# Spreading the second read and split of the weights over three steps, through two staging tiles

**Trace summary.** One profiled execution on the slowest core, in us unless ns is written; L12 is line 12 of the kernel. 1 busy time (PEld: TensorE's weight loads), 2 busy tenths in 40 slices (PEclk: granted clock), 3 DMA queues, 4 the chain that ended last, 5 costly groups with the idle time before them and its releaser, 6 DMA issues. The chain is left out here.

```text
span 1291.2 us, 16429 instructions
## 1 busy us (share of the span) xinstructions
PE 1068.5 (83%) x5888; PEld 553.2 (43%) x5888; DVE 897.5 (70%) x1708; ACT 563.2 (44%) x814; POOL 322.6 (25%) x281
## 2 busy tenths in 40 slices
PE   3467876999989898898857557899999999999965
PEld 3134432443535353333222224555555555555532
DVE  5586588878877785675454534688888787888862
ACT  0114344554545454454643312455555544445441
POOL 3001012223322231222333200232223322223331
PEclk9678787998999899898969778999999999999988
DMA  6443444748475564542644341111211121122000
GB/s 193 129 139 105 123 141 128 220 133 263 123 232 187 161 176 94 153 131 75 203 155 167 99 183 46 58 66 66 78 70 65 66 82 66 65 79 86 34 17 33
DMA packets 77424, 151.56 MB, mean 117 GB/s; under 512 B 28768, under 2 KB 33504, under 8 KB 76320
## 3 DMA queue, kind: packets, MB, share of 16 engines
q1 hardware_dynamic: 59376, 95.71, 23.7%
q10 hardware_dynamic: 12096, 33.58, 7.7%
q0 software_dynamic: 5872, 21.24, 5.3%
HBM read 106.45 MB, written 44.04 MB: 117 GB/s over the span
## 5 line engine op out<-in xcount | busy, mean ns | idle before, releaser
L1055 DVE TENSOR_REDUCE NMAX<-pm 128x4 f32<-128x512 f32 x256 | 164.2, 684 | 97.1 <-PE pm L394 96.6
L720 ACT ACTIVATE PT<-ps,SCALE 128x512 f32<-128x512 f32 x256 | 161.0, 680 | 115.7 <-PE ps L394 112.7
L1478 PE MATMUL t_pa<-IT,t_XT 128*128 128x512 f16 x768 | 172.5, 381 | 1.5 <-DVE t_XT L1822 1.5
L394 PE MATMUL pm<-WU,IT 128*128 128x256 f16 x512 | 89.3, 292 | 61.2 <-DVE NMAX L1055 40.7
L394 PE MATMUL pw<-INV,W1MP 128*128 128x512 f16 x256 | 94.0, 409 | 49.1 <-DVE MSG L1086 49.1
L1731 POOL TENSOR_TENSOR t_RSTD<-t_VE,t_MHALF 128x1 f32<-128x1 f32 x48 | 33.8, 703 | 328.8 <-DVE t_VE L1776 328.8
L1478 PEld LDWEIGHTS t_pa<-IT,t_XT 128*128 128x128 f16 x768 | 75.4, 98 | 86.5 <-issue 2.0
L741 ACT ACTIVATE H<-pw,HBB,HSB 128x512 f32<-128x512 f32 x64 | 49.8, 778 | 129.1 <-PE pw L394 128.8
L394 PE MATMUL pw<-XW,W1P 128*128 128x512 f16 x384 | 99.5, 397 | 1.9 <-DVE XR L1103 1.9
L1646 ACT ACTIVATE t_XBF<-t_XB,t_NMR,t_RSTD 128x1024 bf16<-128x1024 f32 x16 | 19.8, 1240 | 170.8 <-DVE t_NMR L1780 170.8
L394 PEld LDWEIGHTS pm<-WU,IT 128*128 128x128 f16 x512 | 46.8, 101 | 110.6 <-issue 49.1
(11 more groups left out here) (262 smaller groups left out, 2098.4 us busy)
## 6 DMA issues: line engine op xcount, KB each, us to landing
head_messages<-MU SPq DMA_DIRECT2D x64, 256.0 KB, 3.2
WG<-in_ctx_t ACTq DMA_DIRECT2D x8, 1024.0 KB, 4.9
WD<-in_x ACTq DMA_DIRECT2D x8, 1024.0 KB, 6.5
q_parts<-WD SPq DMA_DIRECT2D x32, 256.0 KB, 2.8
IT<-q_parts SPq DMA_DIRECT2D x64, 128.0 KB, 3.1
XR<-in_x ACTq DMA_DIRECT2D x8, 1024.0 KB, 7.6
MSG<-head_messages SPq DMA_DIRECT2D x16, 512.0 KB
x<-XR ACTq DMA_DIRECT2D x16, 512.0 KB, 6.1
```

What stands on the lines that cost most here:

```text
L394: return nc.tensor.matmul(dst, l, r, start=first, stop=last, **kw)
L720: nc.scalar.activation(PT[:, g % 2, 2 * j + e, :], ps[e][:], ACT.Exp, scale=SCALE[:, b % 3:b % 3 + 1]).then_inc(ps_read[e], 1)
L1055: nc.vector.tensor_reduce(NMAX[:, t:t + 2, 2 * p:2 * p + 2], pm[i][:].rearrange("p (t e k) -> p t e k", t=2, k=LAND), AX_X, ALU.max, negat ...
L1478: return nc.tensor.matmul(dst, l, r, start=first, stop=last, **kw)
```

**Old kernel.**

| | before |
|---|---|
| time, median of 3 runs (lowest to highest) | 1297.92 us (1296.48 to 1298.88) |
| the profiled execution: time, span | 1292.97 us, 1291.2 us |
| busy: TensorE, VectorE, ScalarE, GpSimd | 1068.5, 897.5, 563.2, 322.6 us |
| steps 6, 7 and 8 in the trace, roughly | 555 to 619, 619 to 690, 690 to 744 us |
| TensorE busy in 555 to 619, 619 to 690, 690 to 757 us | 55.90, 51.61, 44.51 us |
| granted TensorE clock in those stretches | 0.95, 0.86, 0.87 |
| TensorE waits for the split messages, 620 to 760 us | 34.7 us in 2 waits |
| first and last high part of WG, WD, WU | 627.1, 683.2 us |
| first and last high part of IT | 697.6, 743.0 us |

**Task.**

```python
q = conv1(x, to_q_w, to_q_b)
k = conv1(source, to_k_w, to_k_b)
v = k
k = jnp.einsum('bdm,mk->bdk', k, proj_k)
v = jnp.einsum('bdm,mk->bdk', v, proj_k)
...
scores = jnp.einsum('bdhn,bdhk->bhnk', qh, kh) / DH ** 0.5
prob = jax.nn.softmax(scores, axis=-1)
msg = jnp.einsum('bhnk,bdhk->bdhn', prob, vh).reshape(b, D, N)
msg = conv1(msg, merge_w, merge_b)
h = conv1(jnp.concatenate([x, msg], axis=1), mlp_w1, mlp_b1)
h = jax.nn.relu(batch_norm(h))
return conv1(h, mlp_w2, mlp_b2)
...
x = x + jnp.tanh(g_ffn[0]) * jnp.einsum('bsd,ed->bse', _layernorm(x), identity)     # IT
...
gate_out = _quant_gemm(qg, sg, w_gate, s_wgate)                                   # WG
up_out = _quant_gemm(qu, su, w_up, s_wup)                                         # WU
out = _quant_gemm(qi, si, w_down, s_wdown)                                        # WD
```

**Modification.** The twelve lots of step 7 become eight in step 6 from beat 4 (WG, WD) and four in step 7 from beat 4 (WU); the eight of IT stay in step 8 from beat 7. The four stages become two, of the same size as a stage before: the tile of the projection (PROJ) and a tile that holds the key and query weights side by side (QKW), both free after the last projection. The first two lots are fetched at beat 1 of step 6, and each further lot after the low part two lots before it, across the borders of steps. The five small operations on the common maxima (weight_scales) go from beat 9 to beat 15 of step 5. The work of a beat that belongs to the two layers is moved into a function `layers` on each engine, which changes the order inside a few beats of VectorE (the residual of beats 4 and 6 comes after the low part of the queries).

```diff
-        WQP = sb("WQP", [P, 2, CH, D], F16); WK = sb("WK", [P, CH, D]); BQ = sb("BQ", [P, CH]); BK = sb("BK", [P, CH])
+        QKW = sb("QKW", [P, N]); BQ = sb("BQ", [P, CH]); BK = sb("BK", [P, CH])
...
+        WQP = QKW[:, 0:N // 2].bitcast(F16).rearrange("p (t c d) -> p t c d", t=2, c=CH)
+        WK = QKW[:, N // 2:N].rearrange("p (c d) -> p c d", c=CH)
...
-        STAGES = [IT[:, 0].rearrange("p t n -> p (t n)").bitcast(F32)[:, i * N:(i + 1) * N] for i in range(4)]
-        LAST_STAGES = [PT[:, i // 2].rearrange("p h n -> p (h n)")[:, (i % 2) * N:(i % 2 + 1) * N] for i in range(4)]
+        STAGES = [PROJ[:].rearrange("p t k -> p (t k)"), QKW[:]]
...
-        EARLY = (*WG_LOTS, *WD_LOTS, *WU_LOTS)
-        SPLITS = ((BATCH - 1, 2, EARLY), (BATCH, 7, (*IT_LOTS,)))
-        staged = lambda i: STAGES[i % 4] if i < len(EARLY) else LAST_STAGES[i % 4]
+        SPLITS = ((BATCH - 2, 4, (*WG_LOTS, *WD_LOTS)), (BATCH - 1, 4, (*WU_LOTS,)), (BATCH, 7, (*IT_LOTS,)))
...
                 elif n == IT_LOTS[0]:
-                    act.wait_ge(w_low, len(EARLY))
-                act.wait_ge(again_in[i % 4], 16 * (i // 4 + 1))
-                nc.scalar.activation(lots[n][2][0], lot_view(staged(i), n), ACT.Identity, scale=UP[:, w:w + 1]).then_inc(w_high, 1)
+                    for j in range(2):
+                        act.wait_ge(ps_full[j], BEATS * BATCH)
+                    act.wait_ge(xw_low, CH * (BATCH - 1))
+                if i == 0:
+                    act.wait_ge(w_scale, 5)
+                act.wait_ge(again_in[i % 2], 16 * (i // 2 + 1))
+                nc.scalar.activation(lots[n][2][0], lot_view(STAGES[i % 2], n), ACT.Identity, scale=UP[:, w:w + 1]).then_inc(w_high, 1)
...
-                if s == SCALE_STEP and k == 9:
+                if s == SCALE_STEP and k == 15:
                     weight_scales()
...
                     if i == 0:
-                        for j in range(2):
-                            pool.wait_ge(ps_full[j], BEATS * (BATCH - 1))
-                    elif i == len(EARLY):
-                        pool.wait_ge(pv_full, 8 * BATCH)
-                    if 4 <= i < len(EARLY) or i >= len(EARLY) + 4:
-                        pool.wait_ge(w_low, i - 3)
-                    pool.dma_start(lot_view(staged(i), n), lots[n][1]).then_inc(again_in[i % 4], 16)
+                        for use in (("source", 0), ("k", 0), ("q", 3)):
+                            j, m = pj_place[(BATCH - 1, *use)]
+                            pool.wait_ge(pj_read[j], m + 1)
+                    elif i >= 2:
+                        pool.wait_ge(w_low, i - 1)
+                    pool.dma_start(lot_view(STAGES[i % 2], n), lots[n][1]).then_inc(again_in[i % 2], 16)
...
-                for step, first, of_step in SPLITS:
-                    if s == step and 0 <= k - first - 1 < len(of_step):
-                        i = split_order.index(of_step[k - first - 1]) + 4
-                        if (i < len(EARLY)) == (step == BATCH - 1):
-                            fetch_again(i)
-                if s == BATCH - 1 and k == 1:
-                    for i in range(4):
+                before = split_at(s, k - 1) if k else split_at(s - 1, BEATS - 1)
+                if before is not None:
+                    fetch_again(split_order.index(before) + 2)
+                if s == SPLITS[0][0] and k == 1:
+                    for i in range(2):
                         fetch_again(i)
-                elif s == BATCH and k == 2:
-                    for i in range(4):
-                        fetch_again(len(EARLY) + i)
```

More of the change, by code:

```diff
@@ L177, in attention_phase @@
         xr_ready = sem("xr_ready"); x1_out = sem("x1_out")
-        lot_in = [sem(f"lot_in{i}") for i in range(2)]; again_in = [sem(f"again_in{i}") for i in range(4)]
+        lot_in = [sem(f"lot_in{i}") for i in range(2)]; again_in = [sem(f"again_in{i}") for i in range(2)]
         lot_max = sem("lot_max"); max_out = sem("max_out"); max_in = sem("max_in")
@@ L366, in _ @@
             sp.dma_start(BQB, bq.unsqueeze(0).to_broadcast([P, D])).then_inc(wq_in, 16)
-            sp.dma_start(WK[:], rows(wk_t)).then_inc(wk_in, 16)
+            sp.dma_start(WK, rows(wk_t)).then_inc(wk_in, 16)
             for dst, src in WEIGHTS_IN:
@@ L590, in layer2, with layers @@
                     last.then_inc(pw_full[i], 1)
+            def layers(s, k):
+                if k < 8:
+                    layer2(s - 2, k // 2, k % 2)
+                if k == 7:
+                    layer1(s - 1, 0, 0)
+                elif k >= 8:
+                    layer1(s - 1, k - 8, 1)
+                    if k < 15:
+                        layer1(s - 1, k - 7, 0)
             def beat(s, k):
@@ L609, in beat @@
                     query(s + 2, k - 3)
-                if k < 8:
-                    layer2(s - 2, k // 2, k % 2)
+                layers(s, k)
                 if k == 4:
                     query(s + 2, 1)
[L614 to L619, removed]
                 if k in TURNS:
@@ L754, in high_part, with layers @@
                 elif n == IT_LOTS[0]:
-                    act.wait_ge(w_low, len(EARLY))
-                act.wait_ge(again_in[i % 4], 16 * (i // 4 + 1))
-                nc.scalar.activation(lots[n][2][0], lot_view(staged(i), n), ACT.Identity, scale=UP[:, w:w + 1]).then_inc(w_high, 1)
+                    for j in range(2):
[5 more added lines that the diff above has]
+                nc.scalar.activation(lots[n][2][0], lot_view(STAGES[i % 2], n), ACT.Identity, scale=UP[:, w:w + 1]).then_inc(w_high, 1)
+            def layers(s, k):
+                if k in (6, 10):
+                    store(s - 2, k // 8)
+                if k >= 8:
+                    relu(s - 1, k - 8)
+                if k == 11:
+                    load_xr(s)
             def beat(s, k):
@@ L769, in beat @@
                     query_high(s + 2, k - 3)
[L770 to L773, removed]
+                layers(s, k)
                 if k == 8:
                     load_x(s + 3)
-                elif k == 11:
-                    load_xr(s)
                 if k in TURNS:
@@ L1114, in low_part @@
                 dve.wait_ge(w_high, i + 1)
-                nc.vector.scalar_tensor_tensor(lots[n][2][1], lot_view(staged(i), n), UP[:, w:w + 1], lots[n][2][0],
+                nc.vector.scalar_tensor_tensor(lots[n][2][1], lot_view(STAGES[i % 2], n), UP[:, w:w + 1], lots[n][2][0],
                                                ALU.mult, ALU.subtract).then_inc(w_low, 1)
@@ L1139, in weight_scales, with layers @@
                 nc.vector.reciprocal(UP[:], UNIT[:]).then_inc(w_scale, 1)
+            def layers(s, k):
+                if k in (2, 4, 6, 8):
+                    residual(s - 2, k // 2 - 1)
+                if k == 0:
+                    low_hidden(s - 2, 2 * HC - 1)
+                elif k == 1:
+                    norm_again(s - 1, 0)
+                elif k == 3:
+                    low_again(s - 1, 0)
+                    norm_again(s - 1, 1)
+                elif k == 4:
+                    low_again(s - 1, 1)
+                elif k == 6:
+                    scale(s - 1, 0)
+                elif k == 7:
+                    scale(s - 1, 1)
+                    low_messages(s - 1, 0)
+                elif k == 8:
+                    low_messages(s - 1, 1)
+                if k >= 9:
+                    low_hidden(s - 1, k - 9)
             def beat(s, k):
@@ L1148, in beat @@
                     low_x(s + 2, 0)
-                    norm_again(s - 1, 0)
                 elif k == 2:
                     low_x(s + 2, 1)
-                    residual(s - 2, 0)
+                    layers(s, k)
                     keys(s + 2)
                 elif k == 3:
-                    low_again(s - 1, 0)
-                    norm_again(s - 1, 1)
+                    layers(s, k)
                 elif k == 4:
-                    residual(s - 2, 1)
                     key_parts(s + 2)
                     query_low(s + 2, 0)
-                    low_again(s - 1, 1)
+                    layers(s, k)
                     invert(s - 1)
@@ L1164, in beat @@
                     query_low(s + 2, 1)
[L1165 to L1175, removed]
+                elif k in (6, 7):
+                    query_low(s + 2, k - 4)
                 elif k in (10, 11):
@@ L1181, in beat @@
                     batch_scales(s + 1)
[L1182 to L1185, removed]
+                if k not in (2, 3, 4):
+                    layers(s, k)
                 if 0 <= k - LOT_BEAT < len(measured_in(s)):
@@ L1299, in high_hidden, with layers @@
                     nc.gpsimd.tensor_copy(HH[:, o, n], H[:, o, n]).then_inc(h_high, 1)
-            def beat(s, k):
-                if k in (0, 1):
-                    high_x(s + 2, k)
+            def layers(s, k):
                 if k in (1, 3):
@@ L1311, in beat @@
                     high_hidden(s - 1, k - 8)
+            def beat(s, k):
+                if k in (0, 1):
```

(2 more changed lines are left out.)

**Predicted.** TensorE was taken as bound, in the attention phase's last steps, by a chain through memory that weight fetches delay. Minus 18.6 from freed waits plus 10.3 for step six and two stages gave about minus 8: 1290 us, between 1280 and 1300.

**Effect.** The kernel needs nearly the same time, 0.29% more.

The changed kernel takes 1301.93 us (median of 20 runs, 1295.09 to 1304.72) beside 1296.71 us for the kernel before (median of 20 runs); the ratio is 1.0029, with a 95% interval of 1.0015 to 1.0043 (the two medians alone give 1.0040). It is slower by 0.3 to 0.4%, where 8 us less was forecast. The profiled execution after took 1302.83 us (span 1301.0 us), the one before 1292.97 us: the two traces lie 9.8 us apart, twice what the medians do, so what the traces differ by is read stretch by stretch and not taken as the verdict.

The account below looks back on a forecast made before the run.

Parts of the forecast that it names:

- step 6, with eight lots: Step six: fetches meeting the message reads and INV read, plus a 1.29 us low part between scalings, cost 4 us, an estimate.
- step 7, trip through memory freed of lots: Step seven: VectorE's 14.58 us wait before scaling falls by 7.6 us; a low part ahead of the inversion goes, about 3.
- step 8, trip through memory freed of lots: Step eight: VectorE's 15.02 us wait before scaling falls to step six's 6.99 us, 8.0 us off.
- step 8, lots through two stages: Step eight, last batch's relu path: two lots take 7.3 us instead of 5.2; three such cycles cost 6.3 us.
- the wait of step six: VectorE's 6.99 us before scaling in step six, where no lot moves; used to price the waits of steps seven and eight.
- the strongest way to the other side: Step six: slow two-stage refill stretches beats and lots spoil its chain, about 14 us lost, 1300 us; slower given 0.17.
- The later place of the common maxima: Common maxima moved later: claimed to move only idle time of VectorE.

**Why the prediction was wrong: it looked at the splits alone, and mis-sized two of their terms.**

**The main cause.** The kernel became slower, by a ratio of 1.0029, because the change also reordered VectorE's instructions in beats 4 and 6 of every step. With nothing but the reordering of beat 4 put into the kernel before, the time rose by a ratio of 1.0023 (1.0002 to 1.0045), from 1294.39 to 1297.49 us; with only the reordering of both beats taken out of the changed kernel, the ratio to before was 1.000 (0.9978 to 1.0021). What beat 6 adds was not measured by itself. The prediction began its sum at step six and gave the steps ahead of it nothing. It had the reordering in front of it, as a function that gathers the layers' work, and gave it no term. That is the step that decided the sign. It is not the whole miss: a kernel that is level with the one before also lacks the 8 us that were forecast from the new schedule, and those went in two mis-sized terms, step 6 (7.1 us lost for 4 forecast) and the trip through memory in step 8 (3.0 us gained for 8.0).

**How 0.74 us of moved work costs.** In beat 4 GpSimd adds a bias to XR for 3.74 us, and VectorE's high part of the keys, which reads and writes the on-chip memory, comes during the second of its two instructions and does not end before that one does: it took 1.22 us in the old order, 1.88 in the new, and 0.34 when the addition was moved to ScalarE. The residual reads a matmul's result from PSUM, TensorE's output memory, and takes 0.74 us in all three. In the old order it ran while VectorE would have had to stand still. In the new order it came after the standstill and before the inversion of the softmax sums, whose trip through memory releases TensorE's first layer: 0.66 us later in each of steps 2 to 5, 2.6 us by these lengths alone. TensorE shows a second way to the same delay, step 4 of the kernel before and then of the changed one:

```profile
422.09 1.47 PE L394 MATMUL pj<-WG,WQP 128*128 128x512 f16 x6 [0.49 <-DVE KUNIT L1020]
...
434.63 0.39 PE L395 MATMUL pm<-WU,IT 128*128 128x256 f16 x2 [0.91 <-DVE NMAX L1066]
435.23 0.39 PE L395 MATMUL pm<-WU,IT 128*128 128x256 f16 x2 [0.20 <-DVE NMAX L1066]
```

With the new order it waits 0.9 and 0.2 us for the maxima that VectorE takes right behind the inversion, in place of 0.5 us for the unit of the keys; so it is in steps 2 to 5 of both kernels with the new order, and in none of those with the old one. From the scaling in step 1 to that in step 5 the traces have 307.0 and 307.6 us with the new order and 299.2 to 302.6 with the old, more than 2.6 us; what makes it more was not isolated, and these are single executions.

The Trainium skill, page "SBUF — State Buffer", section "Who interferes with whom", says that VectorE and GpSimd share one pair of ports, that a `tensor_scalar` in a two-port mode and a GpSimd instruction shut each other out for a whole instruction, and that a VectorE instruction with at most one input in SBUF, outside those modes, does not contend. The trace agrees: 1.22 and 1.88 us with the addition running and 0.34 without, and 0.74 us for the residual, beside the addition (old order) and behind it (new order). In which mode the `tensor_scalar` ran, no trace says.

**Steps six to eight: right in kind, wrong in two sizes.** The prediction's minus 8 us was made of four terms. The two traces, cut at the scaling of the messages and at the first instruction INV<-XR of a step, give for them:

| term | forecast | measured |
|---|---|---|
| step 6, with eight lots | +4 | +7.1 (2.5 to the scaling, 4.6 behind it) |
| step 7, trip through memory freed of lots | -10.6 | -9.4, and -0.9 behind it |
| step 8, trip through memory freed of lots | -8.0 | -3.0 |
| step 8, lots through two stages | +6.3 | +7.0 |
| sum | -8 | +0.8 |

The stretch from step 1 to step 5, which had no term, adds 4.4 us. Each figure is from one execution of each kernel.

*Step 8's trip* was priced at the wait of step six, 6.99 us, as if that were the length of an undisturbed trip. It is only what was left of the trip when VectorE came to wait. SyncE's DMA issues, step 8 of the kernel before, with four lots in the queues:

```profile
695.40 1.23 SPq L351 DMA_DIRECT2D MSG<-head_messages  x2
702.60 0.32 SPq L358 DMA_DIRECT2D inverse_sums<-SUMS  x1
711.66 0.58 SPq L361 DMA_DIRECT2D INV<-inverse_sums  x1
```

The changed kernel, with none:

```profile
700.23 1.22 SPq L352 DMA_DIRECT2D MSG<-head_messages  x2
706.20 0.32 SPq L359 DMA_DIRECT2D inverse_sums<-SUMS  x1
712.68 0.59 SPq L362 DMA_DIRECT2D INV<-inverse_sums  x1
```

And the changed kernel with the bias added on ScalarE, whose inversion is done earlier:

```profile
684.65 1.22 SPq L352 DMA_DIRECT2D MSG<-head_messages  x2
687.85 0.32 SPq L359 DMA_DIRECT2D inverse_sums<-SUMS  x1
696.74 0.59 SPq L362 DMA_DIRECT2D INV<-inverse_sums  x1
```

The last line of each can be issued when the 64 KB write of the line above has landed. Counted from the two message reads of 512 KB, that is 16.3 us with the lots, 12.5 without them, and 12.1 when the write is issued 2.8 us sooner after the reads. In steps 7 and 8 of the four kernels with the new schedule, where no lot is fetched as the trip starts, it is 11.6 to 12.5 us, whether the write follows the reads by 3.2 us or by 7.1: as if it did not land before the reads ahead of it on its queue were through. When those reads land, no trace says, so this reason is inferred. In step 8 taking the lots away gave 3.8 us of this count and 3.0 at the scaling; in step 7 the count went from 18.5 to 11.9 us, and there the forecast was close. In step six the write was issued 10.1 us after the reads, and the read behind it followed 3.1 us later.

The rows of the kernel before held the better price. The message reads of steps 6 and 7:

```profile
562.55 1.30 SPq L351 DMA_DIRECT2D MSG<-head_messages  x2
...
628.39 1.27 SPq L351 DMA_DIRECT2D MSG<-head_messages  x2
```

From these reads to the scaling, the trip took 20.1 us in step 6, 25.7 in step 7 and 22.8 in step 8, so that step 6's price would have taken 5.6 us off step 7 and 2.8 off step 8, where the waits gave 7.6 and 8.0. With the new schedule it took 18.3 to 19.0 us in both steps, in four kernels. The kernel before with the reordering alone, lots in place, took 22.9 and 21.3 us: the lots do lengthen the trip, but by a size that one trace gives only to some 2 or 3 us.

*Step 6* was given 4 us for a fetch beside the read of INV and a low part between the scalings. It also had what the prediction reckoned for step 8 alone, ScalarE standing still for the second pair of lots with the exponentials behind it in its order:

```profile
588.44 1.15 ACT L765 ACTIVATE WG<-PROJ,UP 128x1024 f16<-128x1024 f32 x1 [6.64 <-DMA PROJ<-in_wg_t]
...
599.44 1.15 ACT L765 ACTIVATE WG<-QKW,UP 128x1024 f16<-128x1024 f32 x1 [8.21 <-DMA QKW<-in_wg_t]
```

These are lines of ScalarE's timeline of the changed kernel; the second lot is fetched only after a low part that stands behind the scaling, at 593.48, so it waits for INV too. The prediction named this as the strongest way to the other side, at 1300 us. That way is a part of what happened (7.1 us, where it was feared at 14), but not what decided the sign: with the order put back, the same stalls are there (6.29 and 9.61 us) and the time is that of before.

*The two stages in step 8* were priced rightly: 6.3 us forecast, 7.0 in the traces. One cycle of the changed kernel runs from a fetch issued at 740.81 over its high part at 744.79 and its low part at 745.97 to the next fetch into that stage at 747.67, 6.9 us where 7.3 was reckoned. With four stages and the old order, the time was 1288.39 us beside 1294.39, a ratio of 0.9957 (0.9937 to 0.9977), 7.4 us below the same kernel with two. So the new schedule was worth about 6 us, had it kept four stages in step 8 and left VectorE's order alone; the prediction's other three terms, without the 6.3 for the stages, had promised 14.6.

The later place of the common maxima, for which the prediction had no cost, was not run by itself; with the order put back it is part of a kernel that is level with the one before.

**What to carry to other kernels.**

A diff that regroups instructions of a loop is a change of the loop: write out each engine's new order for one whole step before pricing the part that the change is named after. Where GpSimd runs a long instruction, find which of VectorE's instructions must wait for its end, and put those that need not wait in front of them; better still, move GpSimd's work to an engine that is not in the way (1284.93 us here, with the changed order kept). And price a trip through memory by its whole length, from the issue of whatever stands ahead of it on its queue, and not by the wait that another step shows: the wait is only what the engine had no other work to fill.

**What the runs showed of the hardware that was not expected.**

A `tensor_scalar` of 128x256 f32 to f16 takes 0.34 us alone and up to 1.88 us when it comes during one of GpSimd's additions of 1.9 us: it ended 0.15 us after that addition had. Other VectorE instructions ran at full speed in that time: the residual (0.74 us), a reduction from PSUM (0.28 us) and `tensor_scalar` on one column (0.15 us).

A 64 KB write took from 1.5 us to 10.1 us to be followed by the read that waits for it, and in most steps this went by how long before it 1 MB of reads had been put on the same queue: 1.5 us when that was 15 us or more earlier (steps 1 to 4 of every kernel), 3.1 us at 10.1 (step 6 of the kernel before), 6.5 us at 6.0 (step 8 of the changed kernel), 8.9 us at 3.2 (step 8 with the addition on ScalarE). The 10.1 us belong to step 7 of the kernel before, where weight lots were in flight as well. Step 5 does not fit: there the write took 7.9 us (kernel before) although the reads were 15.9 us ahead of it. A 2 KB write that GpSimd had issued 3.7 us earlier took 8.6 us as well, and what held the two was not isolated.
